# Layer 2 attention, first round of batch 0: scores of odd steps in two banks of the value products

### What does this kernel compute?

```python
def _L2_xattn_ref(x, context, mask, Wq, Wkv, Wout, b_out):
    ...
    q = x @ Wq.T
    kv = context @ Wkv.T
    k, v = jnp.split(kv, 2, axis=-1)
    ...
    sim = jnp.einsum('bhid,bhjd->bhij', q, k) * SCALE
    max_neg = -jnp.finfo(sim.dtype).max
    sim = jnp.where(mask[:, None, None, :], sim, max_neg)
    attn = jax.nn.softmax(sim, axis=-1)
    out = jnp.einsum('bhij,bhjd->bhid', attn, v)
    out = out.transpose(0, 2, 1, 3).reshape(B, Nq, HEADS * DIM_HEAD)
    return out @ Wout.T + b_out
```

### Which lines change?

In batch 0, steps 1, 3, 5 and 7 write their scores into banks 0 and 1 of `pv_ps`, and the maxima read them there. The even steps keep `s_ps`. The scores of step 1 have no wait; those of steps 2 to 8 wait for the maxima of two steps before. From step 9 on, and in all other batches, nothing differs. No instruction is added or left out.

```diff
+        spare = lambda b, s: b == 0 and s < QB and s % 2 == 1
+        score_bank = lambda b, s, w: pv_ps[:, w, :] if spare(b, s) else s_ps[w][:]
+        last_user = lambda b, s: s - 2 if b == 0 and 2 <= s <= QB else s - 1
...
-                        dve.tensor_tensor_reduce(out=probs[n % 4][:], in0=s_ps[w][:], in1=mask_b[b % 2][:], scale=-1.0, scalar=3e38,
+                        dve.tensor_tensor_reduce(out=probs[n % 4][:], in0=score_bank(b, s, w), in1=mask_b[b % 2][:], scale=-1.0, scalar=3e38,
...
-                    if (b, s) > (0, 0):
-                        pe.wait_ge(*m.max_ready.after(UNITS * b + 2 * s))
+                    if b > 0 or s > 1:
+                        pe.wait_ge(*m.max_ready.after(UNITS * b + 2 * (last_user(b, s) + 1)))
...
-                            ins = pe.matmul(s_ps[w][BLK * c:BLK * (c + 1), :], q[rows, g, BLK * qb:BLK * (qb + 1)], kT[rows, g, :],
+                            ins = pe.matmul(score_bank(b, s, w)[BLK * c:BLK * (c + 1), :], q[rows, g, BLK * qb:BLK * (qb + 1)], kT[rows, g, :],
```

### What did one profiled run look like?

One profiled execution on the slowest core, in us unless ns is written; L12 is line 12 of the kernel. 1 busy time (PEld: TensorE's weight loads), 2 busy tenths in 40 slices (PEclk: granted clock), 3 DMA queues, 4 the chain that ended last, 5 costly groups with the idle time before them and its releaser, 6 DMA issues. The chain is left out here.

```text
span 1713.3 us, 44203 instructions
## 1 busy us (share of the span) xinstructions
PE 1497.1 (87%) x16713; PEld 810.6 (47%) x16764; DVE 1301.8 (76%) x3513; ACT 1030.0 (60%) x2227; POOL 569.6 (33%) x618
## 2 busy tenths in 40 slices
PE   5886999997758999999998799987899887999975
PEld 3632344442423555555555566654566652333333
DVE  4636788884968787878777799857899557899848
ACT  2331666665936575656665399843898532777764
POOL 0206646620110000000001599614899114243200
PEclk9985999998869999999999999998999995999997
DMA  5124333301010000000000000010100003222100
GB/s 171 29 37 129 84 64 83 71 18 38 14 39 2 3 9 9 9 4 8 29 2 3 7 1 0 1 49 8 42 0 0 11 11 81 50 46 45 31 2 25
DMA packets 60284, 54.21 MB, mean 32 GB/s; under 512 B 9610, under 2 KB 52798, under 8 KB 59974
## 3 DMA queue, kind: packets, MB, share of 16 engines
q1 hardware_dynamic: 59238, 51.32, 12.5%
q10 hardware_dynamic: 864, 0.39, 0.1%
HBM read 30.59 MB, written 1.05 MB: 18 GB/s over the span
## 5 line engine op out<-in xcount | busy, mean ns | idle before, releaser
L1928 ACT ACTIVATE probs_l2x<-probs_l2x,nmax_l2x 128x512 f32<-128x512 f32 x256 | 182.7, 715 | 160.8 <-DVE nmax_l2x L1799 160.7
L1799 DVE CUSTOM_DVE_ANT_0 probs_l2x<-s_ps_l2x,mask_b_l2x 128x512 f32<-128x512 f32 x256 | 166.4, 687 | 92.2 <-PE s_ps_l2x L2009 90.7
L1072 DVE CUSTOM_DVE_ANT_0 junk_l1x<-s_ps_l1x,mask_b_l1x 128x512 f32<-128x512 f32 x256 | 166.3, 687 | 50.0 <-PE s_ps_l1x L1273 45.7
L1075 DVE TENSOR_REDUCE nmax_l3x<-s_ps_l3x 128x1 f32<-128x512 f32 x256 | 163.8, 684 | 33.8 <-PE s_ps_l3x L1273 32.1
L1134 ACT ACTIVATE pT_l1x<-st_ps_l1x 128x1024 f32<-128x1024 f32 x128 | 131.2, 1025 | 79.7 <-PE st_ps_l1x L1258 79.3
L1811 DVE STREAM_TRANSPOSE pT_l2x<-probs_l2x 128x512 f32<-128x512 f32 x256 | 166.4, 688 | 0.0
L2009 PE MATMUL s_ps_l2x<-kT_l2x_first,q_l2x 64*32 64x512 f32 x2048 | 144.7, 622 | 16.8 <-DVE nmax_l2x L1799 15.9
L2025 PE MATMUL pv_ps_l2x<-pT_l2x,v_l2x_first 32*64 32x256 f32 x4096 | 122.3, 379 | 2.5 <-issue 2.5
L2620 POOL TENSOR_TENSOR rn_l2a_first<-ssc_l2a_first,consts 128x16 f32<-128x16 f32 x28 | 109.1, 3896 | 20.2 <-DVE ssc_l2a_first L2647 19.9
L2790 ACT ACTIVATE probs_l2a<-minus_s_l2a,nmax_l2a 128x128 f32<-128x128 f32 (+1 forms) x256 | 106.1, 424 | 9.5 <-DVE nmax_l2a L2695 9.5
L2025 PEld LDWEIGHTS pv_ps_l2x<-pT_l2x,v_l2x_first 32*64 32x64 f32 x4096 | 90.0, 131 | 39.2 <-issue 15.3
(11 more groups left out here) (531 smaller groups left out, 3576.5 us busy)
## 6 DMA issues: line engine op xcount, KB each, us to landing
mask_i_l1x<-in_mask SPq DMA_DIRECT2D x8, 512.0 KB, 4.0
maskT_i_l1x<-in_mask_t SPq DMA_DIRECT2D x8, 512.0 KB, 5.0
kT_l1x_first<-parts_l1x_first SPq DMA_DIRECT2D x60, 64.0 KB
kT_l3x_first<-parts_l3x_first SPq DMA_DIRECT2D x60, 64.0 KB
q_l1x<-parts_l1x_first SPq DMA_DIRECT2D x90, 32.0 KB
q_l3x<-parts_l3x_first SPq DMA_DIRECT2D x90, 32.0 KB
ctxT_l0x<-in_ctxT SPq DMA_DIRECT2D x9, 256.0 KB, 3.1
rows_l0x<-in_ctx SPq DMA_DIRECT2D x9, 256.0 KB, 4.0
```

The costliest lines, as they stand in the source:

```text
L1072: dve.tensor_tensor_reduce(out=junk[w][:], in0=s_ps[w][:], in1=mask_b[b % 2][:, j, :], scale=-1.0, scalar=3e38, op0=ALU.add, op1=ALU.min, ...
L1075: dve.tensor_reduce(to, s_ps[w][:], AX.X, ALU.max, negate=True).then_inc(m.s_drained[w].sem, 1)
L1799: dve.tensor_tensor_reduce(out=probs[n % 4][:], in0=s_ps[w][:], in1=mask_b[b % 2][:], scale=-1.0, scalar=3e38, op0=ALU.add, op1=ALU.min, a ...
L1928: act.activation(probs[n % 4][:], probs[n % 4][:], ACT.Exp, bias=nmax[:, b % 2, n:n + 1], scale=-1.0, accum_out=sums[:, r, w, qb:qb + 1]). ...
```

### What were the times without the change?

| | |
|---|---|
| time, median of 3 | 1713.63 us (1713.26 to 1714.95) |
| profiled execution | 1715.15 us, its span 1713.3 us |
| busy share of the span | PE 87%, VectorE (DVE) 76%, ScalarE (ACT) 60%, GpSimd (POOL) 33% |
| mean granted clock of TensorE | 0.933 |
| maxima of layer 2's attention (L1799) | 256, from 489.8 to 933.7 us |
| VectorE's idle time ahead of them, until the scores (L2009) | 90.7 us |

### What was predicted before the run?

With a step of lead for the scores, VectorE's own work was to bound each first-round step at 2.45 us. 1713.6 - 6.3 = 1707.3, with 0.4 us taken off the gain: 1707.7 us, between 1705.8 and 1711.0.

### Faster or slower?

About level: a run takes 0.31% less time than it did.

| | before | after |
|---|---|---|
| time, median of 10 runs each | 1717.25 us (1713.26 to 1722.68) | 1712.76 us (1709.08 to 1715.99) |
| ratio | | 0.9969, 95% interval 0.9957 to 0.9982 |
| profiled execution, its span | 1715.15 us, 1713.3 us | 1711.88 us, 1710.0 us |
| mean granted clock | 0.933 | 0.936 |
| maxima of step 0 to maxima of step 8 | 25.71 us | 18.99 us |

The account below looks back on a forecast made before the run.

Parts of the forecast that it names:

- the forecast step of 5.9 us: Whole kernel: maxima of step 8 in batch 0 come 6.3 us earlier, with 0.4 us taken off that gain.
- The 0.4 us set aside for the query projections: Between scores of steps 5 and 6: two Q projections may run at the low clock and hold up step 6.
- The lead should last to the end: From step 9 on: old alternation returns, all work waits only for work that moved with it; 6.3 us lead stays.
- the strongest case against it: Second round and later: clock stays at 1.2 GHz, twelve steps at 0.87 us give back 10.4 us; 1717.7 us.

### Why was the prediction right about the first round and wrong about what comes after?

- **Direction.** A faster kernel by 0.35% was forecast, 0.31% was measured (0.18% to 0.43%).
- **The time itself.** 1707.7 us was named, at most 1711.0; 1712.76 was measured. Two things lie between. The base was the median of three runs, 1713.63; ten runs of the same kernel gave 1717.25, and with it the forecast step of 5.9 us would have ended at 1711.3, also above the range. And the lead that leaves the stretch is 3.57 us, not 5.9, as told below. That the whole-kernel ratio (0.9969) comes so near the forecast one (0.9965) is in part luck: the traces show the smaller lead, and the ratio's interval is too wide to see it.
- **The first round: right.** The forecast was that with two more banks for the odd steps' scores (the spare banks) a step is bound by VectorE's own work, 2.45 us and not 3.37, and that the maxima of step 8 come 6.3 us earlier. They came 6.72 us earlier (18.99 us after the first maxima, before 25.71), at 2.42 us a step. The forecast had allowed for scores at 1.2 GHz (1.96 us), hidden behind VectorE; they ran at 2.4 GHz (1.09 us) in every step but one, and where they did take 1.96 us, at step 5, the distance stayed 2.42 us, so the hiding is shown too, for one step. The 0.4 us set aside for the query projections was not needed: the step behind them took 2.41 us.
- **"The lead should last to the end": the step that failed.** The forecast argued that from step 9 on all work waits only for work that moved with it. That holds for the waits and not for the durations. With the spare banks the scores of step 8 are done a step early, and the scores of step 9 need the same pair of banks, which the maxima of step 8 leave only 3.61 us later. TensorE stands idle all that time, its granted clock falls from 1.00 to 0.50, two steps' scores take 1.96 us each and two key projections 3.39 us together, where before they took 1.09 and 1.98; from step 9 on both stand in the chain again, so VectorE waits for them (0.84, 0.70 and 1.81 us). 6.72 us of lead became 3.57 us. The forecast had a low clock there only as the strongest case against it, as a clock that never rises, for twelve steps and 10.4 us; here it had risen and fell in a wait that the change itself makes, for two steps and two projections, and cost 3.15 us.
- **That this is the cause is shown by one run, and a second agrees.** With 14 dummy matmuls (3.19 us) in the idle time, and not one wait changed, the clock stayed at 1.00 and the lead reaching step 11 was 6.71 us; the whole kernel took 1712.06 us. With the spare banks kept for two more steps, so that the idle time of 3.61 us falls apart into shorter ones, it was 25.30 us from the first maxima to the scores of step 11 where the changed kernel took 28.93, and the whole kernel took 1711.18 us; this one changed two waits as well.
- **What the gain was made of.** The main cause of the measured gain is that TensorE's low clock in the first round no longer sets the pace. The kernel before, with five dummy matmuls behind the scores of each of steps 0 to 8 but step 5 (query projections follow there) and its alternation between TensorE and VectorE untouched, had steps of 2.49 us where it had taken 3.37, came to step 8 in 20.68 us instead of 25.71, and took 1711.91 us, as fast as the changed kernel or faster (ratio 0.9961, against 0.9969 and 0.9977 for the changed kernel in two sessions; the intervals overlap). So 5.03 us of the 6.72 are the slow scores in the chain, and only 1.69 us are the overlap at the full clock. The two remedies overlap, so the sum goes by that order: a second pair of banks would hide slow scores too, as step 5 shows. And the kernel before was traced once, with its clock low from step 1 to step 5. The prediction named the low clock as what makes a step 3.37 us long, but did not split the gain by it: had it asked what the alternation costs at 2.4 GHz (under 0.1 us a step, to be read from the maxima at 510.22 and 512.71 us in the trace of the kernel before, 2.49 us apart), it might have looked for the clock at the place where the spare banks end too.
- **The whole time and the stretch.** The stretch gives 3.57 us, the ratio 5.3 us (3.1 to 7.4) in one session and 0.9977 in the other, 3.9 us (1.9 to 5.8). They agree within their intervals. In the pair of traces the part behind the stretch, where no instruction differs, is 2.2 us shorter after (1713.3 - 541.68 = 1171.6 us and 1710.0 - 540.59 = 1169.4 us), and the part ahead of it 2.5 us longer; over six traces of this kernel pair and its variants the part behind it takes 1169.4 to 1172.5 us, and the largest lead has the longest, so these are differences between executions and not work of the change.

The Trainium skill, page "TensorE: Matmul & The Clock Gate", "Part 1: The HAM clock gate", says that the clock has two levels and is set by how busy TensorE has been lately, with the low one as the default. The trace agrees: 0.50 was granted from 512 to 517, behind 3.61 us of idle time, and 1.00 in the same place once that time was filled. The same page of the Trainium skill, under "Loop structure matters more than you think", has a sketch in which VectorE's copy out of PSUM does not cost TensorE its clock, with the next matmuls following immediately. Here they do not follow immediately, and a wait of 3.61 us for VectorE alone (DMA share 0.00 from 506 to 512) was enough for the fall.

### What carries over to other kernels?

Where two engines take turns over one buffer, first read TensorE's granted clock in that stretch: here 5.0 of 6.7 us were the low clock standing in the chain, and dummy matmuls in the idle time bought them without a second buffer. When a lead is won in one stretch, look at the place where it ends: the engine that is ahead waits there once for the step that it is ahead (3.61 us of idle time here, where it had been 1.19), and if that engine is TensorE and the wait is followed by short, alternating work, part of the lead can go to the clock. Try to end the double buffering where other TensorE work falls into that wait: here two steps later, where two key projections do, which kept 6.8 us in place of 3.6.

### What did the runs show of the hardware that was not expected?

- A small shift in spacing went with the other clock. In the kernel before, scores of 1.09 us were followed by 1.50 us of idle time and the next ones took 1.96 us, and so on for five steps, at 0.50 from 494 to 506; with the scores of step 1 right behind those of step 0, the next gaps were 0.64, 0.64 and 1.32 us and the scores of steps 1 to 4 stayed at 1.09 us. The length of the gaps alone does not decide it: in the same trace of the kernel before, from 509 to 520 us, scores with gaps of 1.19 to 1.49 us between them kept 1.09 us. What does decide it stays open.
- The pattern repeats: in four executions of three kernels with the spare banks the scores of step 5, and only they among steps 0 to 8, took 1.95 or 1.96 us, though these executions had reached the stretch at times that differ by up to 5.5 us (first scores at 486.80 to 492.31 us).
- Once low at steps 9 and 10, the clock rose within the two key projections (3.39 us in all, and 1.09 us for the scores behind them).
